# Fused 1x1-plus-depthwise convolution of an attention stage: nine taps per output bank, or seven matmuls of 128 rows over shifted copies

### What does this kernel compute?

```python
x = x + attn_out                                   # x1, 96 channels
hdn = conv1x1_bn(x, w1, s1, b1)                    # 96 -> 384 channels, with a bias
hdn = depthwise_3x3(hdn, wdw, padding=1) + bdw     # nine taps for each of 384 channels
hdn = relu(hdn)
mlp_out = conv1x1_bn(hdn, w2, s2, b2)              # 384 -> 96
x = x + mlp_out
```

### What was edited?

The same products are packed in seven tiles of up to 128 rows in place of nine of 97. Three kinds of planes are kept for each parity and part, each of 128 partitions and 34x34 columns:

- `xp`: partitions 0 to 95 as before, partitions 96 to 127 a copy of channels 0 to 31 shifted by one column. Read at column 0 for each of the three row shifts, one matmul does all 96 channels of tap dx=0 and 32 channels of dx=1.
- `xq`: channels 32 to 95 twice, plain and shifted by one. Read at column 1: the rest of dx=1 and 64 channels of dx=2, again three row shifts.
- `xr`: channels 0 to 31 three times, shifted by 0, 1 and 2 rows, read at column 2 (the rest of dx=2), and nine constant planes for the bias, one for each tap: 105 rows, one matmul.

The copies are made by six DMAs for each part of each image (`pack`), issued by SP between `load_x` and `store_xn`. The high part's copies wait for both `x1_high`, the low part's for both `x1_low`. `conv` runs all 14 matmuls on the high planes first and waits for the low ones in its third part; its parts are now seven matmuls each. The first matmul of an image waits for the copies of the high part instead of for `x1_low`. The bias planes are written once by 18 DMAs out of a tile of ones; the tap matrices are built from two to four pieces for each of 21 turns.

```diff
-        xp = [[sb(f"xp{p}_{h}", [CH + 1, HW + 2, HW + 2], F16) for h in (0, 1)] for p in (0, 1)]
+        xp = [[sb(f"xp{p}_{h}", [128, HW + 2, HW + 2], F16) for h in (0, 1)] for p in (0, 1)]
+        xq = [[sb(f"xq{p}_{h}", [128, HW + 2, HW + 2], F16) for h in (0, 1)] for p in (0, 1)]
+        xr = [[sb(f"xr{p}_{h}", [128, HW + 2, HW + 2], F16) for h in (0, 1)] for p in (0, 1)]
+        ones16 = sb("ones16", [1, HW, HW], F16)
+        PACKED = [(xp, dy, 0, 128) for dy in range(3)] + [(xq, dy, 1, 128) for dy in range(3)] + [(xr, 0, 2, 96 + TAPS)]
...
+            def pack(m, q, T, h):
+                need(e, (s_x1_hi, s_x1_lo)[h], 2 * m + 2)
+                plane = lambda t_, lo, hi: t_[q][h][lo:hi].rearrange("p r c -> p (r c)")
+                for dst, lo, hi, source, shift in ((xp, 96, 128, 0, 1), (xq, 0, 64, 32, 0), (xq, 64, 128, 32, 1), (xr, 0, 32, 0, 0), (xr, 32, 64, 0, HW + 2), (xr, 64, 96, 0, 2 * HW + 4)):
+                    n_ = (HW + 2) * (HW + 2) - shift
+                    e.dma_start(plane(dst, lo, hi)[:, 0:n_], plane(xp, source, source + hi - lo)[:, shift:shift + n_]).then_inc(s_packed[q][h], 16)
...
             def step(n, p, t):
                 store_x2(image(n, p, t, 2), 0)
                 if not isinstance(n, int) or 0 <= n - 1 < NIMG - 2:
                     load_x((n + 1, (p - 1) % 2, t + (p - 1) // 2 + 1))
+                pack(image(n, p, t, 1), 0)
+                pack(image(n, p, t, 1), 1)
                 store_xn(image(n, p, t, 3))
                 store_x2(image(n, p, t, 2), 1)
...
+            for p in (0, 1):
+                for tap in range(TAPS):
...
+                    e.dma_start(xr[p][0][96 + tap:97 + tap, r0:r1, c0:c1], ones16[:, 0:r1 - r0, 0:c1 - c0]).then_inc(s_ones_in, 16)
...
                 for h in (0, 1):
-                    last = e.memset(xp[p][h][:, :, :], 0.0)
+                    for t_ in (xp, xq, xr):
+                        e.memset(t_[p][h][:, :, :], 0.0)
...
-                    e.tensor_scalar(stage[z % 4][:, :], w1_r[:, m, :], wdw_c[:, m, t:t + 1], None, ALU.mult).then_inc(s_tap, 1)
+                    piece = lambda at, c0, c1, k: e.tensor_scalar(stage[z % 4][:, at:at + 32 * (c1 - c0)], w1_r[:, m, 32 * c0:32 * c1], wdw_c[:, m, k:k + 1], None, ALU.mult)
...
             def conv(m, q, T, u, part):
                 if u == 0 and part == 0:
-                    need(e, s_x1_lo, 2 * m + 2)
+                    need(e, s_packed[q][0], 96 * (T + 1))
+                if u == 0 and part == 2:
+                    need(e, s_packed[q][1], 96 * (T + 1))
                 if part == 0:
                     need(e, s_hd, 6 * m + u - 1)
                 h, c = divmod(u, 3)
-                for tap in range(TAPS // PARTS * part, TAPS // PARTS * part + TAPS // PARTS):
-                    dy, dx = divmod(tap, 3)
-                    for wp_, dp in PASSES:
-                        mm = e.matmul(PC[u % 2][:, :], w1T[wp_][:, c, tap, :], xp[q][dp][:, 16 * h + dy:16 * h + dy + 16, dx:dx + HW],
-                                      start=(tap, wp_, dp) == (0, 0, 0), stop=(tap, wp_, dp) == (TAPS - 1, 0, 1))
+                for k in range(TILES * part, TILES * part + TILES):
+                    wp_, dp, tile = (k % 2, 0, k // 2) if part < 2 else (0, 1, k - 2 * TILES)
+                    t_, dy, dx, rows = PACKED[tile]
+                    mm = e.matmul(PC[u % 2][:, :], w1T[wp_][0:rows, c, tile, :], t_[q][dp][0:rows, 16 * h + dy:16 * h + dy + 16, dx:dx + HW],
+                                  start=k == 0, stop=k == 3 * TILES - 1)
```

More of the change, by code:

```diff
@@ L492 @@
 TAPS = 9
+TILES = 7
 def attention_block(nc, x_in, wq, sq, bq, wkv, skv, bkv, wp, sp_, bp, w1, s1, b1, wdw, bdw, w2, s2, b2, g1, be1, x2_dram, xn_dram):
@@ L536, in attention_block @@
         s_x1_lo = ctx.enter_context(nc.semaphore("at_x1_lo"))
+        s_packed = [[ctx.enter_context(nc.semaphore(f"at_packed{p}_{h}")) for h in (0, 1)] for p in (0, 1)]
         s_centred = ctx.enter_context(nc.semaphore("at_centred"))
@@ L585, in attention_block @@
         g1_c = sb("g1_c", [CH, 1]); be1_c = sb("be1_c", [CH, 1])
-        stage = [sb(f"stage{i}", [128, CH + 1]) for i in range(4)]
+        stage = [sb(f"stage{i}", [128, 128]) for i in range(4)]
         wqT = [sb(f"wqT{h}", [CH + 1, MQ], F16) for h in (0, 1)]
         wkvT = [sb(f"wkvT{h}", [CH + 1, KD], F16) for h in (0, 1)]
-        w1T = [sb(f"w1T{h}", [CH + 1, 3, TAPS, 128], F16) for h in (0, 1)]
+        w1T = [sb(f"w1T{h}", [128, 3, TILES, 128], F16) for h in (0, 1)]
         wpT = [sb(f"wpT{h}", [128, 2, CH], F16) for h in (0, 1)]
@@ L634, in attention_block @@
         for m in range(3):
-            for t in range(TAPS):
-                turns.append((stage[(9 * m + t) % 4][:, :], 128, CH + 1, w1T[0][:, m, t, :], w1T[1][:, m, t, :]))
+            for t, (_, _, _, k) in enumerate(PACKED):
+                turns.append((stage[(TILES * m + t) % 4][:, 0:k], 128, k, w1T[0][0:k, m, t, :], w1T[1][0:k, m, t, :]))
         NT = len(turns)
@@ L692, in store_x2 @@
             @only
+            def pack(m, q, T, h):
[4 more added lines that the diff above has]
+                    e.dma_start(plane(dst, lo, hi)[:, 0:n_], plane(xp, source, source + hi - lo)[:, shift:shift + n_]).then_inc(s_packed[q][h], 16)
+            @only
             def store_x2(m, q, T, h):
@@ L713, in _ @@
                 e.dma_start(x32[p][0:CH, :], x_in[p]).then_inc(s_x_loaded[p], 16)
+            for p in (0, 1):
+                for tap in range(TAPS):
+                    ty, tx = divmod(tap, 3)
+                    r0, r1, c0, c1 = max(0, 1 - ty), min(HW, HW + 1 - ty), max(2, 3 - tx), min(HW + 2, HW + 3 - tx)
+                    e.dma_start(xr[p][0][96 + tap:97 + tap, r0:r1, c0:c1], ones16[:, 0:r1 - r0, 0:c1 - c0]).then_inc(s_ones_in, 16)
             images(e, step)
@@ L886, in _ @@
             e.memset(mean_w[:, :], 1.0 / CH); e.memset(sum_w[:, :], 1.0 / X_SCALE)
+            e.memset(ones16[:, :, :], 1.0)
             e.memset(eps_c[:, :], 1e-6).then_inc(s_ones_row, 1)
-            e.wait_ge(s_ones_row, 1)
-            for p in (0, 1):
-                e.memset(xp[p][0][CH:CH + 1, 1:HW + 1, 1:HW + 1], 1.0).then_inc(s_ones_in, 1)
             e.wait_ge(s_w_loaded, W_LOADED[0])
@@ L897, in tap @@
                 def tap(z):
-                    m, t = divmod(z, TAPS)
+                    m, t = divmod(z, TILES)
                     if z >= 4:
                         e.wait_ge(s_turned, plain + z - 3)
-                    e.tensor_scalar(stage[z % 4][:, :], w1_r[:, m, :], wdw_c[:, m, t:t + 1], None, ALU.mult).then_inc(s_tap, 1)
+                    piece = lambda at, c0, c1, k: e.tensor_scalar(stage[z % 4][:, at:at + 32 * (c1 - c0)], w1_r[:, m, 32 * c0:32 * c1], wdw_c[:, m, k:k + 1], None, ALU.mult)
+                    if t < 3:
+                        piece(0, 0, 3, 3 * t)
+                        last = piece(96, 0, 1, 3 * t + 1)
+                    elif t < 6:
+                        piece(0, 1, 3, 3 * (t - 3) + 1)
+                        last = piece(64, 1, 3, 3 * (t - 3) + 2)
+                    else:
+                        for dy in range(3):
+                            piece(32 * dy, 0, 1, 3 * dy + 2)
+                        last = e.tensor_scalar(stage[z % 4][:, 96:96 + TAPS], wdw_c[:, m, :], w1_r[:, m, CH:CH + 1], None, ALU.mult)
+                    last.then_inc(s_tap, 1)
                 if q == 0:
                     for z in range(3): tap(z)
-                if q >= plain and q - plain + 3 < 27:
+                if q >= plain and q - plain + 3 < 3 * TILES:
                     tap(q - plain + 3)
@@ L909, in _ @@
                 e.tensor_tensor(lo, turn_bank(q)[0:k, 0:rows], hi, ALU.subtract).then_inc(s_w_lo, 1)
-            e.wait_ge(s_w_lo, NT); e.wait_ge(s_ones_in, 2); e.wait_ge(s_pc, 5)
+            e.wait_ge(s_w_lo, NT); e.wait_ge(s_ones_in, 2 * 16 * TAPS); e.wait_ge(s_pc, 5)
             e.memset(kmax[:, :], 0.0).then_inc(s_start, 1)
```

### Where does the old version spend its time?

How to read it: one execution, slowest core, us unless ns; L and a number is a source line. 1 busy time by engine, 2 the same in 40 slices (tenths; PEclk the granted TensorE clock), 3 DMA queues, 4 the chain that set the end, 5 groups by cost and what they waited for, 6 DMA issues and landing times. The chain is left out here.

```text
span 6861.5 us, 230479 instructions
## 1 busy us (share of the span) xinstructions
PE 6285.6 (92%) x97977; PEld 3597.3 (52%) x97977; DVE 5498.5 (80%) x8000; ACT 3813.5 (56%) x5690; POOL 4758.8 (69%) x3268
## 2 busy tenths in 40 slices
PE   7999999999959999999999998999999999996887
PEld 3444444444425556555555655556555656564333
DVE  5666666666658888888888888888888888886998
ACT  3444444444416666665666665666665666664776
POOL 2333333333318888888888887888888888886776
PEclk9999999999979999999999999999999999998999
DMA  0000000000010000000000001000001000001221
GB/s 15 20 25 19 19 24 19 23 19 24 17 41 3 3 3 3 3 19 27 3 3 3 3 3 44 3 3 3 3 3 43 3 3 3 3 3 50 68 70 55
DMA packets 92457, 120.14 MB, mean 18 GB/s; under 512 B 23696, under 2 KB 73136, under 8 KB 91568
## 3 DMA queue, kind: packets, MB, share of 16 engines
q1 hardware_dynamic: 91568, 106.87, 5.4%
HBM read 53.67 MB, written 52.79 MB: 16 GB/s over the span
## 5 line engine op out<-in xcount | busy, mean ns | idle before, releaser
L241 ACT ACTIVATE nn_yy<-nn_P 128x612 f32<-128x612 f32 x1200 | 817.0, 681 | 1658.4 <-DVE nn_P L330 1640.4
L397 PE MATMUL nn_P<-nn_hh,nn_w 64*64 64x256 f16 x38400 | 1533.9, 273 | 220.0 <-DVE nn_nl L341 109.5
L209 POOL TENSOR_TENSOR nn_hf<-nn_hf,nn_sr 128x512 f32<-128x512 f32 (+1 forms) x800 | 1439.8, 1821 | 155.2 <-DVE nn_sr L363 155.2
L220 POOL TENSOR_TENSOR nn_hl<-nn_hf,nn_hh 128x512 f16<-128x512 f32 (+1 forms) x768 | 1266.7, 1649 | 312.2 <-ACT nn_hh L253 303.3
L397 PEld LDWEIGHTS nn_P<-nn_hh,nn_w 64*64 64x64 f16 x38400 | 1018.4, 106 | 839.2 <-issue 671.5
L404 PE MATMUL nn_P<-nn_nh,nn_w 64*64 64x512 f16 x19200 | 1314.5, 379 | 79.4 <-DVE nn_nl L341 9.9
L1104 PE MATMUL at_PC<-at_xp,at_w1T 97*128 97x512 f16 x5184 | 1235.8, 383 | 0.3 <-POOL at_xp L762 0.3
L330 DVE SCALAR_TENSOR_TENSOR nn_P<-nn_P,nn_xs 128x612 f32<-128x612 f32 x1200 | 960.8, 801 | 236.1 <-PE nn_P L397 213.1
L336 DVE TENSOR_TENSOR nn_P<-nn_P,nn_nh 128x612 f32<-128x612 f32 x1200 | 960.3, 800 | 213.0 <-ACT nn_nh L246 206.1
L397 PE MATMUL nn_P<-nn_hl,nn_w 64*64 64x256 f16 x19200 | 992.1, 270 | 3.7 <-issue 3.6
L341 DVE SCALAR_TENSOR_TENSOR nn_nl<-nn_P,nn_nh 128x612 f16<-128x612 f32 x1200 | 952.2, 794 | 34.4
(11 more groups left out here) (208 smaller groups left out, 7352.9 us busy)
## 6 DMA issues: line engine op xcount, KB each, us to landing
xn_scratch<-at_xb SPq DMA_DIRECT2D x128, 114.8 KB
nn_xs<-xn_scratch SPq DMA_DIRECT2D x48, 306.0 KB, 3.1
at_x<-in_x SPq DMA_DIRECT2D x32, 384.0 KB, 3.3
x_scratch<-at_x SPq DMA_DIRECT2D x64, 192.0 KB, 2.1
h_scratch<-nn_hf SPq DMA_DIRECT2D x48, 256.0 KB, 2.9
ml_xt<-x_scratch SPq DMA_DIRECT2D x32, 384.0 KB, 4.3
ml_ht<-h_scratch SPq DMA_DIRECT2D x128, 96.0 KB
out<-ml_ot SPq DMA_DIRECT2D x64, 192.0 KB, 2.1
```

The costliest lines, as they stand in the source:

```text
L209: e.tensor_tensor(hf[c][:, g, :], hf[c][:, g, :], sr[c][:, :].unsqueeze(1).broadcast_to((128, g.stop - g.start, A_COLS)), ALU.mult).then_i ...
L220: e.tensor_tensor(hl[c][:, g, :], hf[c][:, g, :], hh[c][:, g, :], ALU.subtract).then_inc(h_lo[n], 1)
L241: e.activation(half(yy[k % RING][:, :]), Pv[k % 2], ACT.Ln).then_inc(logged, 1)
L397: return pe.matmul(out[:, 0:AC, rows_y] if near else out[:, 1:BC, rows_y], w1[rows, wp, a, 1 if near else 0, k, cols], (hh, hl)[dp][u][row ...
```

### How long did it take before?

| | before |
|---|---|
| median of three runs | 6859.09 us |
| the profiled execution, its own time | 6863.22 us |
| its span in the profile | 6861.5 us |
| PE busy | 6285.6 us (92%) |
| DVE / ACT / POOL busy | 80% / 56% / 69% |
| conv matmuls (L1104) | 5184 |
| first and last L1104 matmul start | 82.0 us and 1951.2 us |

### What was predicted before the run?

PE's matmul stream was taken as the bound; 247.7 us for matmuls removed, less 24, 7, 5.5 and 0.6 for waits, copies, end images and start-up, saves 210.6: 6652.6 us on the profiled scale, 6648 on the median's; range 6614 to 6726.

### What happened to the run time?

Change in run time: -2.3%.

The changed kernel takes 6704.9 us (median of four, 6698.21 to 6705.41) against 6862.0 for the one before beside it: a ratio of 0.9767, 95% interval 0.9751 to 0.9782. That is 157 us less where 211 were forecast; 6648 us was the forecast and 6614 to 6726 its range. The profiled execution took 6705.41 us, 157.8 less than that of before.

What follows compares the result with a forecast made beforehand.

Steps and rivals of the forecast that it cites:

- the prediction's own signs: Forecast wrong if the period is under 51.6 or over 54, or another engine than POOL and DMA precedes PE's idle time.
- The matmuls removed: PE's convolution: six plain matmuls fewer a bank at 0.215 us each, 7.74 us an image, 247.7 us saved in 32 images.
- The column-1 surcharge: Convolution matmuls read from column 1 take 0.230 us, from column 0 or 2 0.215; nine a bank remain, on xq.
- The wait at project(i1, 1): PE waits for the last a_low, 0.72 us, 0.8 with the semaphore, in each of 30 steps: 24 us given back.
- it stays 11.43 us long: Chain from mlp_out(i1, 0) to the last a_low keeps its length, while PE's way to project(i1, 1) shrinks to 10.71 us.
- x_low's start doesn't move: On POOL: the start of x_low stays put, a reason for taking the wait at project as 0.8 us.
- The copies of the high part: Before an image's first conv: issues 0.46 us apart, landing 2.07, PE waits 0.24 us, 7 us in 30 steps.
- Rival B: High-part copies late each image: issues 0.94 us apart, wait 2.6 us, saving 134, time 6725 us; chance 0.15.
- First and last image: Before the first conv, waiting for copies: 3.3 us lost in the first image, 2.2 in the last, together 5.5.
- Start-up: Extra memsets and the 18 DMAs of ones covered; fewer turns against more pieces for the tap matrices: +0.6 us.
- A: PE stays the bound: no wait at project(i1, 1), copies in time; saving 242, time 6617 us; chance 0.10.
- C: Slower: shifted copies broken up, 1.73 us to issue, 6.7 to land, PE waits 11.2 and 4.2; 7140 us; chance 0.04.

Runs made afterwards that it cites:

- e3: Changed kernel with x_low(i0) on POOL moved behind the last a_low, a_low(i1, 3): 6679.5 us, ratio 0.9726 to the kernel before.
- e8: Kernel before, nine taps, with two reorders (x_low behind the last a_low; x2_make and sum_clamp ahead of context_scale): 6861.0 us, ratio 0.9993.
- e4: Changed kernel with x2_make(i2, 1) and sum_clamp(i2, 0) on DVE ahead of context_scale and block_diag: 6681.7 us, ratio 0.9731 to the kernel before.
- e10: e9 with q_max(i0, 0) and k_max(i0) on DVE ahead of var_b and refine_root: 6591.3 us, ratio 0.9606 to the kernel before.
- e2: Changed kernel with a separate wait for each plane's copies of the high part: 6672.8 us, ratio 0.9720 to the kernel before.
- e6: e5 with xq copied with shifts of one and two and read at column 0: 6623.1 us, ratio 0.9644 to the kernel before.
- e7: Changed kernel with the three passes of each tile interleaved and one wait for all copies at the first matmul: 6885.3 us, ratio 1.0027.
- e9: e6 with q_rows(i0, 0) on PE moved ahead of conv(i2, 5, 2): 6620.2 us, ratio 0.9646 to the kernel before.
- e5: Changed kernel with the edits of e2, e3 and e4 together: 6635.6 us, ratio 0.9658 to the kernel before.

### Why was the prediction right, and what was off?

The time fell inside the range and the saving was three quarters of the forecast. But by the prediction's own signs the account behind it was not right: the period of 54.05 us is over the 54 that it named, and DVE stands ahead of part of PE's idle time, where only POOL and a DMA were named. The 1152 matmuls and their price were right; what PE's idle time gives back of them was put at 37 us and is 90.

**The matmuls removed** held as worked out. The count is 4032; with every wait removed and even columns the period is 50.61, and 59.1 - 7.74 = 51.36, less the 0.77 of the columns, is 50.59. So the 7.74 us an image (0.215 for each) were there. By the 0.131 us that the Trainium skill (TensorE: Matmul & The Clock Gate, Back-to-back issue gap) states they would have been 4.7; the trace does not agree with it. 128 rows cost what 97 did: the matmuls of `xp` (128 rows) and `xr` (105) have a median of 379 ns, as those of 97 rows had.

**The column-1 surcharge** was read rightly, and that it stays with `xq`: 393 ns in the mean against 381.

**The wait at project(i1, 1)** was right in mechanism and half as frequent: 0.8 us in each of 30 steps was taken, and it was 1.2 us in 16 of 29, 19 us instead of 24. The step that failed is "it stays 11.43 us long", with "x_low's start doesn't move": the chain is 11.84 us long where `x_low` starts first and 10.27 where `refine_e` does, against the 10.71 that PE takes. Both starts had moved. Counted from the start of `mlp_out(i1, 0)`, `x_low` began at 6.13 and `refine_e` at 6.89 before the change, 0.8 us apart in every image; after it `x_low` begins at 6.55 and `refine_e` at 6.56 or 6.48. `refine_e` came forward because DVE no longer waits 0.35 us for `x_sum` on PE, whose place moved up with the shorter convolution parts. `x_low` went back because `a_high(i1, 2)` stands in ACT's list behind work that waits for DVE's `floor(i3, 1)`, now 1.46 instead of 0.55 us behind `mlp_out`. That a `refine_e` of 1.92 us was a held one was read rightly (e3, e8).

**The copies of the high part** is the first term that was mis-sized: 7 us were forecast, 1.33 x 30 = 40 it was. Most of it is the price of issue, 0.64 us in place of 0.46, five times over: 0.85 us. From the issue of the last copy to the first conv it is 2.33 us in the mean, where 2.07 were taken. Where `refine_e` wins its race the listed wait is 1.43 us in the mean instead of 0.94: the `back_x` on DVE that follows takes 4.12 us, until 0.5 us after `x_low` and the two POOL instructions behind it are done, and the first copy is issued at P + 3.25 instead of P + 2.97:

```profile
987.09 4.12 DVE L1016 TENSOR_TENSOR at_nt<-at_xm,at_ny 96x512 f32<-96x512 f32 x1
```

Landing, bounded by 2.1 and 6.7 us, was 2.0 to 2.6 in the median by kind of copy, near the row taken; the last of six is of the kind in the last row:

```profile
at_xq<-at_xp SPq DMA_DIRECT2D x64, 144.4 KB, 2.6
...
at_xr<-at_xp SPq DMA_DIRECT2D x64, 68.0 KB, 2.0
```

Rival B, issues 0.94 apart, asked for 2.6 us; the wait lay between it and the forecast, a little nearer the forecast. That the whole time, 6705, is nearer B's 6725 than the forecast's 6648 speaks for B only by chance: 21 us of the distance are the next term, which B does not have.

**The wait before centring(i2, 1)** is the term that was left out, 0.70 x 30 = 21 us. It needs `sum_clamp(i2, 0)`, which stands in DVE's list behind `block_diag`; my list of waits close behind PE stopped short of it. e4 removes it. These two, 33 + 21, less 5 at project, are 49 of the 53 us by which the saving fell short.

**First and last image** hold the other 4, and most of that is a term put at nothing, the clock. In the last step PE waits 2.7 us for the copies, and the six matmuls behind the wait take 2.46 us where 1.46 is usual, at a granted clock of 0.58; in all this costs 4.4 us where 2.2 were forecast:

```profile
1755.02 2.46 PE L1137 MATMUL at_PC<-at_xp,at_w1T 128*128 128x512 f16 x6 [2.71 <-DMA at_xr<-at_xp]
```

In the first image 4.0 us are lost before the first conv (3.3 forecast) and some 2.0 after it, again at a granted clock of 0.50. Start-up gave 1.1 us of this back.

**The copies of the low part** were never waited for, as forecast. **Start-up** was covered: the tap matrices were ready 0.5 us earlier (41.5 us), not 0.6 later, and the 18 small DMAs had been issued by 28.1 us.

Of the rivals, A (PE stays the bound) is what e10 reaches, only after four reorders, the separate waits of e2 and the even columns of e6. C (slower) did not happen. A slower kernel is near for another reason than C's, as e7 shows: the same matmuls and copies in the other order of passes are slower than nine taps. What carries the change is "high passes first" as much as the packing.

### What carries over to other kernels?

When the bounding engine's stream gets shorter, list every wait in its hand-written order with its slack and subtract the savings up to that point: all that had less slack than that appears at once, and here the waits added up. Slack read before the change need not hold: two starts on different engines that were 0.8 us apart met after it. And a wait long enough to let the clock fall costs more than itself. Let a consumer wait for each copy at the instruction that reads it, rather than for all of them at the first. And look at what a reordered operation really waits for, which may be its own engine's list (e9, e10), before it is moved.

### What was not expected of the hardware?

- A wait of PE of 4.8 us in each image let the granted clock fall to 0.50 for the next 4.4 us (e7); in the changed kernel the 2.7 us wait of the last step was followed by a slow stretch too, while its waits of up to 1.7 us in the steady part were not. The wait of e7 costs nearly half as much again through the clock.
- A float16 matmul of 512 columns whose moving operand is read from column 1 of its plane comes every 0.230 us, from column 0 or 2 every 0.215 (e5 against e6; column 2 in the earlier trace rows and `xr`).
- Copies inside SBUF by plain rows of 2.3 KB take 0.60 us of SP each, 0.64 apart, with 32 rows or 64; the loads from memory with 96 rows came 0.46 apart at the start and one in the loop took 0.34.
- `refine_e` on DVE and `x_low` on POOL start within 0.1 us of each other after the change, and the one that starts second is longer: `refine_e` 2.66 us instead of 0.69, or `x_low` 2.61 instead of 2.13. Which one it is changes from image to image, so one image doesn't give the mean cost: 16 images of 29 have the wait in one profile of this kernel, 13 in another.
